# A local attention stack: cosine products read from PSUM, a third projection bank, and steps of three engines moved

## The chip, the cores and the metric

The kernel runs on one core of one Trainium2 chip. The core has a matrix engine (TensorE, PE in the profile), a vector engine (VectorE, DVE), a scalar engine (ScalarE, ACT), a general engine (GpSimd, POOL) and queues that start transfers (here SyncE's, SP). Each engine runs its own instruction stream in order; semaphores join the streams. The metric is the time of one execution on the device, in microseconds.

## What is computed

The input is x of shape 4 x 1024 x 128. Four sublayers follow one another, each as x + layernorm(sublayer(layernorm(x))). The first is causal attention with 16 heads, the third attention whose logits are a product of two low-rank scores, the fourth rotary attention with a mixture of eight experts. The second, the local stack, is what this case is about. It has six layers, each of them:

```
x = attn_layer(shift_tokens(x), Wqkv, q_scale, k_scale, Wo) + x
x = ffn_layer(shift_tokens(x), g, b, W1, b1, W2, b2) + x

attn_layer: q, k, v = split(x @ Wqkv)            # 16 heads of 64
    q = l2norm(q) * q_scale;  k = l2norm(k) * k_scale
    q = q * cos * scale + rotate_half(q) * sin * scale
    k = k * cos / scale + rotate_half(k) * sin / scale
    windows of 32 queries see their own and the previous window of keys, masked
    return softmax(8 q k^T) v @ Wo
ffn_layer: a, gate = split(layernorm(x) @ W1 + b1);  return (a * gelu(gate)) @ W2 + b2
```

`shift_tokens` moves half of the channels by one token. All of it is in float32.

## The kernel before

`local_stack` works through 24 passes (6 layers x 4 batches), each of 8 tiles of 128 tokens. It is pipelined over tiles: in step s of a pass an engine works on tile `a` (projections, rotation, norms), on the tile before it `b1` (transposed queries and keys, scores, maxima, exponentials) and on the one before that `b2` (transposed probabilities, mix with the values, output projection, residual). The feed-forward takes four tiles together (a group `g`) and is spread over four steps, the stages: stage 0 transposes x and takes moments, stage 1 transposes the normalized rows and makes the gate's three products and Gelus, stage 2 the other three products, stage 3 the second product (`w2`) and the settling of the stream. With 8 tiles a pass there are two groups, 48 in all.

What sets the order is written by hand: each engine has a function `step` that issues its parts for one step, and each part waits on semaphores (`need`). The parts:

- TensorE, `project_(now, j)` L1623: x (`xsT`) times a sixth of Wqkv, 512 columns, into one bank of PSUM `pA`; j 0 and 1 are queries, 2 and 3 keys, 4 and 5 values. `feed_up(now, f)` L1723 uses the same banks. `BANK` (L1447) deals the banks out in the order p0 to p4, feed-forward products if any, p5, and `wait_bank` makes a product wait for the reader of what the bank held before: `raw_ready` (ScalarE's copy) for j 0 to 3, `v_copied` for 4 and 5, the Gelu or the hidden product for the feed-forward.
- TensorE, others: `turn_weights` L1632 (transposed probabilities), `turn_qk` L1654, `mix` L1642 (probabilities times values, 128 small products into `pS`), `turn_att` L1667, `scores` L1677 (mask and 128 small products into `pS`), `attend_out` L1694 (output projection, 8 pairs accumulated into `pO`), `feed_first` L1703 (stage 0, 1: transposes into `pF`; stage 3: `w2`). All transposes but those of the feed-forward go through `pT[0]` and `pT[1]`, four heads' pairs each.
- ScalarE: `evict` L1785 copies a projection from `pA` to `raw` in SBUF, `square` L1792 squares it, `copy_weights`, `copy_qk`, `copy_att` empty `pT`, `value` L1813 copies values, `gelu` L1819, `exponentials` L1824 (two halves of eight instructions), `fetch` L1777 reads the next tile from the stream. A Gelu needs its table loaded (L1859) and the exponential's loaded again after it (L1866).
- VectorE: `cosine(a, j)` L1910 multiplies a projection by a table into `qk`; `squares` L1927 sums the squares, `roots` L1933 turns sums to reciprocal norms in eight small instructions, `add_turned` L1956 adds the rotated part, `maxima` L1962, `total` L1900, `normalize` L1918 (mix result from `pS` times reciprocals into `att`), `residual` L1968, `moments` L1980, `center` L1991, `hidden` L1998, `settle_tile` L2005.
- GpSimd: `rotate` L1578 (two multiplications of halves of `raw` by sines into `rot`), `scale` L1592 (`qk` by the reciprocal norms), the tail of keys L1607 and the power for the feed-forward's norm L1613.
- SyncE's queue copies value windows (L1512, L1515), sixteen transfers a tile.

## Time and profile before

| | |
|---|---|
| median of three runs | 7331.09 us (7322.0 to 7331.83) |
| profiled execution | 7332.8 us, span 7331.1 us |
| TensorE / VectorE / ScalarE / GpSimd busy, share of the span | 85% / 74% / 55% / 33% |
| mean granted TensorE clock | 0.925 of full speed |
| cosine products L1915, 768 of them | 1022.6 us |
| projections L1629 | 1190.3 us |

Shares are over the whole span, which holds four sublayers with different limits; a stage has to be read by itself. Busy time of a pipelined TensorE is not TensorE at its peak. In a timeline row the first number is the start, the second the length, and a bracket at the end tells how long the engine had been idle and what released it.

### The profile page before, as it was taken

Reading aid. Unit: us, or ns where it says so; the run is one execution under the profiler, and the core shown is the slowest. Engines: PE = TensorE matmul, PEld = TensorE weight load, DVE = VectorE, ACT = ScalarE, POOL = GpSimd, SP = SyncE. Lnnn points to the kernel's source line nnn. Section 1 sums busy time; section 2 is a strip of 40 time slices with the busy share of each in tenths; the row PEclk is TensorE's granted clock in tenths of the full one; section 3 lists DMA queues with packets and bytes.
Section 4 is the critical chain, followed back from the end, with each engine's and each line's share of the span. In section 5 each row is a group of like instructions: output and inputs, shape, how many; then the busy total and the mean of one; then the engine's idle time right before and its main releaser. Section 6 shows DMA issues by size and latency. Waiting matters only on the chain. (4 is left out here: it accounts for less than half of the span.)

```text
span 7331.1 us, 213811 instructions
## 1 busy us (share of the span) xinstructions
PE 6201.0 (85%) x80192; PEld 3648.3 (50%) x80192; DVE 5455.3 (74%) x9914; ACT 4049.9 (55%) x8862; POOL 2425.2 (33%) x1545
## 2 busy tenths in 40 slices
PE   6888688888888888888888888868999768888898
PEld 3333355555555555555555555533444433334555
DVE  6655699898998899889889989876555565564444
ACT  3444476667666766676667666654434334443222
POOL 1000355555555555555555555510000000000000
PEclk8888799999999999999999999989999878888999
DMA  2010122222222222222222222223222120001000
GB/s 67 28 30 27 40 54 54 55 69 55 55 66 58 55 57 69 52 55 63 60 54 55 66 58 55 54 92 104 65 69 52 48 54 27 26 26 33 1 0 12
DMA packets 326499, 370.06 MB, mean 50 GB/s; under 512 B 80208, under 2 KB 219600, under 8 KB 325584
## 3 DMA queue, kind: packets, MB, share of 16 engines
q1 hardware_dynamic: 325584, 357.87, 19.1%
q8 instruction: 573, 9.39, 0.6%
...
## 5 line engine op out<-in xcount | busy, mean ns | idle before, releaser
L1588 POOL TENSOR_TENSOR rot_local<-raw_local,tab_local 128x512 f32<-128x512 f32 x768 | 1282.3, 1691 | 380.1 <-ACT raw_local L1790 366.2
L1629 PE MATMUL pA_local<-wqkv_local,xsT_local 128*128 128x512 f32 x2304 | 1190.3, 619 | 107.4 <-ACT vt_local L1817 58.6
L1596 POOL TENSOR_TENSOR qk_local<-qk_local,inv_local 128x1024 f32<-128x1024 f32 x384 | 733.3, 1910 | 1082.6 <-DVE inv_local L1954 899.9
L1915 DVE TENSOR_TENSOR qk_local<-raw_local,tab_local 128x512 f32<-128x512 f32 x768 | 1022.6, 1351 | 2.6 <-ACT raw_local L1790 2.6
L1830 ACT ACTIVATE pr_local<-pS_local,mx_local 128x64 f32<-128x64 f32 x3072 | 676.6, 350 | 388.8 <-DVE mx_local L1966 388.8
L1960 DVE TENSOR_TENSOR qk_local<-qk_local,rot_local 128x1024 f32<-128x1024 f32 x384 | 661.8, 1724 | 6.0
L1790 ACT ACTIVATE raw_local<-pA_local 128x512 f32<-128x512 f32 x768 | 454.7, 641 | 351.2 <-PE pA_local L1629 343.8
L832 DVE TENSOR_REDUCE peaks_low_rank<-ring_low_rank 128x1 f32<-128x512 f32 (+3 forms) x608 | 399.7, 663 | 333.1 <-PE ring_low_rank L717 218.3
L920 ACT ACTIVATE prob_low_rank<-s_low_rank 128x1024 f32<-128x1024 f32 (+3 forms) x384 | 310.9, 811 | 493.6 <-PE s_low_rank L770 266.7
L832 DVE TENSOR_REDUCE peaks_rope<-ring_rope 128x1 f32<-128x512 f32 (+3 forms) x608 | 376.5, 659 | 257.9 <-PE ring_rope L717 213.1
L832 DVE TENSOR_REDUCE peaks_mha<-ring_mha 128x1 f32<-128x512 f32 (+3 forms) x608 | 376.5, 659 | 254.8 <-PE ring_mha L717 212.3
L1629 PEld LDWEIGHTS pA_local<-wqkv_local,xsT_local 128*128 128x128 f32 x2304 | 365.7, 193 | 371.0 <-issue 178.9
L920 ACT ACTIVATE prob_rope<-s_rope 128x1024 f32<-128x1024 f32 (+3 forms) x384 | 306.6, 812 | 386.3 <-PE s_rope L766 208.5
L920 ACT ACTIVATE prob_mha<-s_mha 128x1024 f32<-128x1024 f32 (+3 forms) x384 | 306.7, 812 | 383.6 <-PE s_mha L766 205.3
L1795 ACT ACTIVATE sq_local<-raw_local 128x512 f32<-128x512 f32 x768 | 489.6, 638 | 0.0
L1663 PEld LDWEIGHTS pT_local<-ident,qk_local 128*128 128x128 f32 x3072 | 393.1, 152 | 169.9 <-issue 151.8
L1930 DVE TENSOR_REDUCE ssq_local<-sq_local 128x16 f32<-128x1024 f32 x384 | 464.2, 1209 | 0.0
L1663 PE MATMUL pT_local<-ident,qk_local 128*128 128x128 f32 x3072 | 442.6, 291 | 7.3 <-POOL qk_local L1596 6.1
L1700 PEld LDWEIGHTS pO_local<-aoT_local,wo_local 128*128 128x128 f32 x3072 | 371.0, 192 | 73.2 <-issue 68.1
L766 PE MATMUL s_low_rank<-q_low_rank,k_low_rank 96*128 96x512 bf16 (+7 forms) x1536 | 376.3, 334 | 30.9 <-DMA q_low_rank<-npkT_low_rank 30.7
L714 PE MATMUL ring_low_rank<-k_low_rank,q_low_rank 96*128 96x512 bf16 (+3 forms) x1536 | 367.7, 333 | 20.2 <-DMA k_low_rank<-scratch_low 20.2
L1700 PE MATMUL pO_local<-aoT_local,wo_local 128*128 128x128 f32 x3072 | 381.5, 277 | 0.3 <-issue 0.2
...
## 6 DMA issues: line engine op xcount, KB each, us to landing
...
k_low_rank<-scratch_low SPq DMA_DIRECT2D x128, 128.0 KB
...
```

What stands on the lines that cost most here:

```text
L832: dve.reduce_max(peaks[:, part, h:h + len(segs), qt % CH], src[:, 0:len(segs) * wide].rearrange("p (a b) -> p a b", b=wide), AX.X).then_in ...
L920: act.activation(prob[s % 4][:, :, off:CW], s2[s % 2][:, :, off:CW], ACT.Exp).then_inc(exped.sem, 1)
L1588: ins_ = pool.tensor_tensor(ro[:, :, m * half:(m + 1) * half], rw[:, :, (1 - m) * half:(2 - m) * half], sine, ALU.mult)
L1596: pool.tensor_tensor(part, part, inv[:, m, :].unsqueeze(2).broadcast_to([P, H, DH]), ALU.mult).then_inc(scaled[m].sem, 1)
L1629: pe.matmul(bank_of(now, "p", j)[:], xsT[a.s % 4][:, 0:P], wqkv[:, j * CW:(j + 1) * CW], start=True, stop=True) \
L1663: ins_ = pe.transpose(pT[p // 4][:, p % 4, :], src[:, p, :], c.ident[:])
L1700: ins_ = pe.matmul(pO[:, 0:P], wo[:, p, :], aoT[:, p, :], start=p == 0, stop=p == HP - 1)
L1795: act.activation(sq[:, j, :], raw[:, j, :], ACT.Square).then_inc(sq_ready.sem, 1)
L1830: ins_ = act.activation(pr[:, p, h, :], pS[:, h, p, :], ACT.Exp, bias=mx[:, h * HP + p:h * HP + p + 1])
L1915: dve.tensor_tensor(qk[a.s % 2][:, j, :].rearrange("p (h d) -> p h d", d=DH), raw[:, j, :].rearrange("p (h d) -> p h d", d=DH), table, ALU ...
L1930: dve.reduce_sum(ssq[:, m, :], sq[:, 2 * m:2 * m + 2, :].rearrange("p a (h d) -> p (a h) d", d=DH), AX.X) \
L1960: dve.tensor_tensor(q, q, rot[:, 2 * m:2 * m + 2, :], ALU.add).then_inc(added[m].sem, 1)
```

## The change

1. `pA` has three banks in place of two; the bank order is dealt modulo 3. To make room, `pO` is gone: the output projection accumulates into `pT[1][:, 0, :]`, waits for both halves of `aoT` before its first product, and the residual reads it there. `turn_weights` therefore waits for the previous residual before it writes `pT[1]`.
2. `cosine` reads the projection from its bank in PSUM and no longer from `raw`. It still waits for `raw_ready`. A bank of j 0 to 3 is free once the product is done (`u_ready`), and `evict` drops its own wait on `u_ready`. GpSimd and the squares still read `raw`.
3. TensorE's order: the feed-forward transposes of stage 0 and 1 go from ahead of the transposed queries to behind the transposed keys; the first two feed-forward products go behind `turn_att`; the last value projection goes from the step's end to behind the scores, ahead of `w2` and of the output projection.
4. ScalarE's order: the copy of the normalized rows goes behind the third square; the Gelus and their tables go behind `copy_att`; the second value copy goes ahead of both halves of the exponentials.

```diff
@@ -1378,10 +1378,9 @@
         stats, work = sb("stats", [P, CH, 6]), sb("work", [P, 9, CH])
         xn1, xnT = sb("xn1", [P, CH, D]), sb("xnT", [P, CW])
         gate = sb("gate", [P, NF, CW])
-        pA = [ps(f"pA{n}", [P, CW]) for n in range(2)]
+        pA = [ps(f"pA{n}", [P, CW]) for n in range(3)]
         pS = ps("pS", [P, 2, HP, DH])
         pT = [ps(f"pT{n}", [P, CH, P]) for n in range(2)]
-        pO = ps("pO", [P, CW])
         pF = ps("pF", [P, CW])
 
         G = lambda n, k=1: c.new_signal(n, k)
@@ -1447,8 +1446,8 @@
         FULL = [(s, k, j) for s in range(TB) for k, j in [("p", j) for j in range(5)] +
                 ([("f", f) for f in range(NF)] if s % 4 == 3 else [("f", NF + f) for f in range(NF)] if s % 4 == 0 else []) +
                 [("p", 5)]]
-        BANK = {item: i % 2 for i, item in enumerate(FULL)}
-        assert len(FULL) % 2 == 0
+        BANK = {item: i % 3 for i, item in enumerate(FULL)}
+        assert len(FULL) % 3 == 0
 
         def bank_of(now, kind, j):
             return pA[BANK[(now.s, kind, j)]]
@@ -1463,7 +1462,7 @@
                     continue
                 there = now.spot if k <= at and s == now.s else now.spot.back((now.s - s) % TB)
                 if kind_ == "p":
-                    unit, sig, count = there, (raw_ready, v_copied)[j_ // QKC], j_ % QKC + 1
+                    unit, sig, count = there, (u_ready, v_copied)[j_ // QKC], j_ % QKC + 1
                 else:
                     unit, sig, count = feed(there)[1], (gelu_ready, hid_ready)[j_ // NF], j_ % NF + 1
                 if unit is None or not unit.exists():
@@ -1635,6 +1634,8 @@
                         need(pe, exp_ready, b2, 2)
                     if p % 4 == 0:
                         need(pe, aoT_ready, b2, p // 4 + 1 - 2)
+                    if p == 4:
+                        need(pe, x1_ready, b2, 0)
                     ins_ = pe.transpose(pT[p // 4][:, p % 4, :], pr[:, p, :, :].rearrange("p a d -> p (a d)"), c.ident[:])
                     if p % 4 == 3:
                         ins_.then_inc(PT_done.sem, 1)
@@ -1695,9 +1696,9 @@
                 need(pe, wo_in, Layer(b2.layer), 16)
                 need(pe, x1_ready, b2, 0)
                 for p in range(HP):
-                    if p % 4 == 0:
-                        need(pe, aoT_ready, b2, p // 4 + 1)
-                    ins_ = pe.matmul(pO[:, 0:P], wo[:, p, :], aoT[:, p, :], start=p == 0, stop=p == HP - 1)
+                    if p == 0:
+                        need(pe, aoT_ready, b2, 2)
+                    ins_ = pe.matmul(pT[1][:, 0, :], wo[:, p, :], aoT[:, p, :], start=p == 0, stop=p == HP - 1)
                 ins_.then_inc(wo_done.sem, 1)
 
             def feed_first(now):
@@ -1739,8 +1740,6 @@
                     turn_weights(b2)
                 if a:
                     project_(now, 2)
-                if now.g and now.stage < 2:
-                    feed_first(now)
                 if b1:
                     turn_qk(b1, 0)
                 if b2:
@@ -1749,24 +1748,26 @@
                     project_(now, 3)
                 if b1:
                     turn_qk(b1, 1)
+                if now.g and now.stage < 2:
+                    feed_first(now)
                 if a:
                     project_(now, 4)
                 wide = now.g and now.stage in (1, 2)
+                if b2:
+                    turn_att(now)
                 if wide:
                     feed_up(now, 0)
                     feed_up(now, 1)
-                if b2:
-                    turn_att(now)
                 if b1:
                     scores(b1)
                 if wide:
                     feed_up(now, 2)
+                if a:
+                    project_(now, 5)
                 if now.g and now.stage == 3:
                     feed_first(now)
                 if b2:
                     attend_out(b2)
-                if a:
-                    project_(now, 5)
 
             walk(pe, step)
 
@@ -1786,7 +1787,6 @@
                 a = now.a
                 need(act, proj, a, j + 1)
                 need(act, rot_ready, a, j // 2 + 1 - 2)
-                need(act, u_ready, a, j + 1 - QKC)
                 act.activation(raw[:, j, :], bank_of(now, "p", j)[:], ACT.Copy).then_inc(raw_ready.sem, 1)
 
             def square(a, j):
@@ -1840,10 +1840,6 @@
                 if a:
                     evict(now, 2)
                     square(a, 0)
-                if g and now.stage == 1:
-                    need(act, nT_done, g, 1)
-                    need(act, ffn_in, Layer(g.layer), 16 * 6)
-                    act.activation(xnT[:], pF[:], ACT.Identity, scale=gain[:], bias=shift_[:]).then_inc(xnT_ready.sem, 1)
                 if b1:
                     copy_qk(b1, 0)
                 if a:
@@ -1853,24 +1849,26 @@
                     copy_qk(b1, 1)
                 if a:
                     square(a, 2)
+                if g and now.stage == 1:
+                    need(act, nT_done, g, 1)
+                    need(act, ffn_in, Layer(g.layer), 16 * 6)
+                    act.activation(xnT[:], pF[:], ACT.Identity, scale=gain[:], bias=shift_[:]).then_inc(xnT_ready.sem, 1)
+                if a:
                     value(now, 0)
                     square(a, 3)
-                if g and now.stage == 1:
-                    act.preload_act_table(ACT.Gelu)
-                    gelu(now, 0)
-                    gelu(now, 1)
                 if b2:
                     copy_att(b2)
                 if g and now.stage == 1:
-                    gelu(now, 2)
+                    act.preload_act_table(ACT.Gelu)
+                    for f in range(NF):
+                        gelu(now, f)
                     act.preload_act_table(ACT.Exp)
                 if a and (now.s < TB - 1 or more):
                     fetch(Tile_(a.n, a.s + 1) if now.s < TB - 1 else Tile_(a.n + 1, 0), later)
-                if b1:
-                    exponentials(b1, 0)
                 if a:
                     value(now, 1)
                 if b1:
+                    exponentials(b1, 0)
                     exponentials(b1, 1)
 
             b1_ = b1
@@ -1907,13 +1905,14 @@
                 need(dve, totd, b2, 1)
                 dve.reciprocal(tot[:], tot[:]).then_inc(inv_ready.sem, 1)
 
-            def cosine(a, j):
+            def cosine(now, j):
+                a = now.a
                 need(dve, raw_ready, a, j + 1)
                 if j == 0:
                     need(dve, k_turned, a, 2 - 4)
                 table = tab[:, a.s, 2 * (j // 2), :].unsqueeze(1).broadcast_to([P, CW // DH, DH])
                 dve.tensor_tensor(qk[a.s % 2][:, j, :].rearrange("p (h d) -> p h d", d=DH),
-                                  raw[:, j, :].rearrange("p (h d) -> p h d", d=DH), table, ALU.mult).then_inc(u_ready.sem, 1)
+                                  bank_of(now, "p", j)[:].rearrange("p (h d) -> p h d", d=DH), table, ALU.mult).then_inc(u_ready.sem, 1)
 
             def normalize(b2):
                 need(dve, pv_done, b2, 1)
@@ -1972,10 +1971,10 @@
                 need(dve, xsT_ready, b2, 1)
                 need(dve, x2_done, b2.group(), 0 if s == CH - 1 else -1)
                 held = xsT[s % 4]
-                dve.tensor_tensor(x1[k][LO, at:at + P], pO[LO, 0:P], held[LO, 0:P], ALU.add)
+                dve.tensor_tensor(x1[k][LO, at:at + P], pT[1][LO, 0, :], held[LO, 0:P], ALU.add)
                 if s == CH - 1:
-                    dve.tensor_tensor(x1[1][HI_, 0:1], pO[HI_, P - 1:P], held[HI_, P:P + 1], ALU.add)
-                dve.tensor_tensor(x1[k][HI_, at + 1:at + P + 1], pO[HI_, 0:P], held[HI_, 1:P + 1], ALU.add).then_inc(x1_ready.sem, 1)
+                    dve.tensor_tensor(x1[1][HI_, 0:1], pT[1][HI_, 0, P - 1:P], held[HI_, P:P + 1], ALU.add)
+                dve.tensor_tensor(x1[k][HI_, at + 1:at + P + 1], pT[1][HI_, 0, :], held[HI_, 1:P + 1], ALU.add).then_inc(x1_ready.sem, 1)
 
             def moments(g):
                 need(dve, xt_done, g, 1)
@@ -2019,15 +2018,15 @@
                 if g and now.stage == 1:
                     center(g)
                 if a:
-                    cosine(a, 0)
-                    cosine(a, 1)
+                    cosine(now, 0)
+                    cosine(now, 1)
                 if b2_:
                     normalize(b2_)
                 if a:
-                    cosine(a, 2)
+                    cosine(now, 2)
                     squares(a, 0)
                     add_turned(a, 0)
-                    cosine(a, 3)
+                    cosine(now, 3)
                     squares(a, 1)
                 if g and now.stage == 2:
                     hidden(now, 0)
```

## Rows read from the trace of the kernel before

**Rows 1.** Windows: length, busy us of PE, PEld, DVE, ACT, POOL; clock; local stack.

```profile
855.00:4805.00 3950.00, 3400.54 (x62517) 2253.64 (x62517) 3532.70 (x5688) 2727.39 (x7016) 2288.27 (x1397) 0.97 0.23 58
```

**Rows 2.** Windows view, same columns: five tiles, from maximum to maximum.

```profile
3014.00:3037.00 23.00, 17.76 (x319) 11.48 (x319) 19.70 (x42) 15.95 (x38) 12.79 (x8) 0.93 0.23 56
3037.00:3056.90 19.90, 17.70 (x326) 11.21 (x325) 18.50 (x26) 14.99 (x38) 11.50 (x7) 1.00 0.22 54
3056.90:3075.20 18.30, 17.78 (x327) 11.80 (x327) 17.92 (x25) 12.82 (x35) 11.84 (x7) 1.00 0.22 54
3075.20:3094.20 19.00, 16.70 (x336) 12.02 (x336) 17.14 (x28) 12.82 (x35) 11.82 (x7) 1.00 0.24 59
3094.20:3119.00 24.80, 18.71 (x319) 12.06 (x318) 20.19 (x42) 16.00 (x38) 12.75 (x8) 0.86 0.21 51
```

**Rows 3.** Tile and line views, VectorE: duration min/median/max in ns, first and last start.

```profile
L1915 DVE TENSOR_TENSOR qk_local<-raw_local,tab_local x768: 676/1446/2389, 861.0 to 4742.9; 128x512 f32<-128x512 f32 x192
...
L1960 DVE TENSOR_TENSOR qk_local<-qk_local,rot_local x384: 1207/1232/2594, 865.9 to 4750.7; 128x1024 f32<-128x1024 f32 x192
...
L1922 DVE TENSOR_TENSOR att_local<-pS_local,tot_local x384: 679/688/694, 897.6 to 4772.2; 128x512 f32<-128x512 f32 x192
```

**Rows 4.** Page, costliest groups: busy us, mean ns, idle before.

```profile
L1915 DVE TENSOR_TENSOR qk_local<-raw_local,tab_local 128x512 f32<-128x512 f32 x768 | 1022.6, 1351 | 2.6 <-ACT raw_local L1790 2.6
```

**Rows 5.** Waits view, 1500 to 4500 us: us in total, times, longest.

```profile
PE pF_local L1714 <- DVE xn_local L1994: 153.8, 37, 4.4
...
PE pS_local L1650 <- issue: 51.8, 37, 1.8
...
PE pS_local L1689 <- issue: 39.6, 52, 1.6
```

**Rows 6.** Lines view, ScalarE, 1500 to 4500 us: busy us, mean ns.

```profile
L1859 ACT ACT_TABLE_LOAD x36 | 46.2, 1283 | 0.7
```

**Rows 7.** Timeline, TensorE, one round: start us, us, line, output and inputs.

```profile
3062.79 1.09 PE L1638 MATMUL pT_local<-ident,pr_local 128*128 128x128 f32 x8 [0.52 <-ACT pr_local L1830]
...
3065.55 1.60 PE L1650 MATMUL pS_local<-v_local,PT_local 64*32 64x64 f32 x128
...
3067.07 1.12 PE L1629 MATMUL pA_local<-wqkv_local,xsT_local 128*128 128x512 f32 x2
...
3072.78 2.84 PE L1720 MATMUL pF_local<-gate_local,w_local 128*128 128x512 f32 x6
...
3075.45 1.95 PE L1700 MATMUL pO_local<-aoT_local,wo_local 128*128 128x128 f32 x16
...
3077.24 2.84 PE L1629 MATMUL pA_local<-wqkv_local,xsT_local 128*128 128x512 f32 x6
```

**Rows 8.** Timeline, VectorE, the round from 3075.25 us; same columns.

```profile
3075.25 1.27 DVE L1966 TENSOR_REDUCE mx_local<-pS_local 128x8 f32<-128x512 f32 x2
...
3078.37 0.74 DVE L2009 SCALAR_TENSOR_TENSOR stream<-pF_local,b_local,x_local 64x512 f32 x1
...
3080.62 1.23 DVE L1960 TENSOR_TENSOR qk_local<-qk_local,rot_local 128x1024 f32<-128x1024 f32 x1
...
3087.31 1.29 DVE L1922 TENSOR_TENSOR att_local<-pS_local,tot_local 128x512 f32<-128x512 f32 x2 [1.25 <-PE pS_local L1650]
...
3091.38 1.77 DVE L1915 TENSOR_TENSOR qk_local<-raw_local,tab_local 128x512 f32<-128x512 f32 x1
...
3094.20 1.27 DVE L1966 TENSOR_REDUCE mx_local<-pS_local 128x8 f32<-128x512 f32 x2
```

**Rows 9.** Timeline: VectorE's moments, sum and centring, and before them ScalarE's exponentials.

```profile
3060.99 1.75 ACT L1830 ACTIVATE pr_local<-pS_local,mx_local 128x64 f32<-128x64 f32 x8
...
3100.23 0.89 DVE L1985 BATCH_NORM_STATS2 stats_local<-pF_local 128x6 f32<-128x128 f32 x4
...
3102.12 1.22 DVE L1903 TENSOR_REDUCE tot_local<-pr_local 128x16 f32<-128x1024 f32 x1
...
3103.55 1.27 DVE L1994 TENSOR_SCALAR xn_local<-pF_local,work_local 128x128 f32<-128x128 f32 x4
```

## The prediction

> **What bounds the kernel now.** I read the windows view first. The local stack takes 3950 us of the 7331.1 us span, and the change touches nothing else. In it VectorE is busy 3532.7 us (89%), TensorE 3400.5 (86%), ScalarE 2727.4 (69%) and GpSimd 2288.3 (58%) [rows 1]. So no engine has more than 14% to give, and a cut of one of them is soon stopped by the next. The same view, cut at each start of the row maxima (L1966), shows the round of one tile. Four rounds make a group with one feed-forward. I name a round by the stages it joins: 0 to 1 takes 23.0 or 24.8 us, 1 to 2 19.9, 2 to 3 18.3, 3 to 0 19.0 [rows 2]. A group is 80.2 or 82.0 us by that, and I take the mean, 81.1; 48 groups make 3893 us, which leaves 57 us of the 3950 for filling and draining. VectorE fills 17.1 to 18.5 us of the last three kinds of round, so it sets them, and in the first it idles 3.3 to 4.6 us.
>
> Then the durations. A cosine product has a minimum of 676 ns and a median of 1446; the normalization, which reads PSUM and has one SBUF tensor, lies between 679 and 694 ns in all 384 cases [rows 3]. Both treat 128x512 elements. The spread of the first comes from operations on GpSimd at the same time: the adds of rotated halves, also with two SBUF tensors, go from 1207 to 2594 ns [rows 3]. In the waits view TensorE stands 153.8 us over 37 groups, 4.2 us each, ahead of the transposes of the normalized rows (L1714), which wait for the centring [rows 5]. That is the idle time of round 0 to 1, and the only rounds with a granted clock under 1.00 are these: 0.93 and 0.86 [rows 2].
>
> **The change, part by part.** My sum is a walk along one round from a maximum M to the next, for each kind, since the edits act on each other. The steps, start to start:
> TensorE [rows 7]: probability transposes to the mix 2.76 us (3062.79 to 3065.55), to the mix's end 4.28, from there through projection 3, key transposes, projection 4, output transposes and scores 5.71 (3067.07 to 3072.78), so 9.99 in all. The second feed-forward product takes 2.67, the output projection 1.79, and three projections 2.84, or 0.95 each. The mask and the scores at the end of the 5.71 are that less four steps of about 0.9, so 2.1.
> VectorE [rows 8]: maxima and roots 3.1 (3075.25 to 3078.37); settling two halves of 0.74 each, 1.5, which leaves 0.75 of the 2.25 up to 3080.62 for the residual; adding rot 1.14 free and 2.5 when GpSimd's scaling holds it. Normalization to the next maxima is 6.89, with the fourth cosine taking 1.77 in place of 0.68. Moments take 1.9, sum and reciprocal 1.4, centring 1.2 [rows 9].
> ScalarE: a half of the exponentials 1.75 [rows 9], a table load 1.28 [rows 6], a copy or Gelu 0.6 to 0.7.
>
> Cosines from PSUM (768): each falls from its mean of 1.351 us [rows 4] to about 0.69, the row of the normalization. In a round the first two then take 1.4 us and the stretch from normalization to maxima 5.8. The durations saved add up to (1.351 - 0.688) x 768 = 509 us, but not all of it is on the path. By minimum and normalization median a free PSUM product costs 12 ns more than a free SBUF one, 9 us over 768, which I leave in the bounds. The Trainium skill, "VectorE: DVE Perf Modes", Specifications, says that VectorE sits closer to SBUF, which speaks against this edit; the row shows 12 ns of it, and by that the forecast would be 9 us later at most.
>
> Third bank: a bank is now free after the cosine, not after ScalarE's copy. Projection 3 waits for cosine 0, projection 4 for cosine 1. These lie before the normalization on VectorE, and projection 3 behind the mix, so only round 0 to 1, where moments and centring come first, has projection 3 late. Queued behind it are key transposes, projection 4, output transposes and scores. In stages 1 and 2 the second feed-forward projection waits for cosine 3. The output projection's new wait (the residual, ahead of the fifth probability transpose) is over at M+3.9, and at M+6.4 with a settling, against transposes from M+5.3 and M+7.3: hidden by two projections. ScalarE's dropped wait for the product was no cost.
>
> Moved transposes of the normalized rows: the 4.2 us wait goes, since the mix and the key transposes now cover it. Moved last value product and copy: exponentials start after them, at M+1.7 and not at M+0.7. SyncE's eight window transfers behind that copy are wanted by the mix two rounds later, some 35 us, so a shift of 1 to 2 us in their start costs nothing; without that cover it would be those 1 to 2 us. Gelus, moved behind the output copies, finish later by about 2 us.
>
> Round 0 to 1. VectorE: 3.1 + 0.75 + 2.5 + 1.9 + 1.4 + 1.2 + 1.4 = 12.2 to the normalization, then 5.8 less the last sum of squares (1.1) = 16.9 to the end of cosine 3; TensorE adds 0.95 and 2.1: 20.0. TensorE's own path (mix ended at M+9.6, projection 3 at M+11.5) ends earlier.
> Round 1 to 2. ScalarE from M: the last feed-forward projection 1.0, Gelu 0.7, table 1.3, fetch 0.35, value copy 0.6, exponentials 3.5 = 7.5. TensorE to the mix's end 4.3, VectorE to cosine 3's end 4.7, then 0.95 and 2.1: 19.5.
> Round 2 to 3. Projections 1.9 and a copy 0.7, exponentials 3.5 = 6.1, mix 4.3, then 5.8: 16.2.
> Round 3 to 0. TensorE without a stop: 2.67 + 1.79 + 2.84 + 9.99 + 0.45 for the moved transposes of x = 17.7.
> These are without the pauses in which TensorE waits for nothing shown: (51.8 + 39.6) / 148 = 0.6 us a tile within mix and scores [rows 5]. With 0.6 each, half of it in round 0 to 1 where the mix has slack, they are 20.3, 20.1, 16.8 and 18.3. I add 0.4 in round 0 to 1 for an add caught behind a rotation, a third of the gap from 1.2 to 2.5, and 0.2 of hand-overs over the rest: 76.1 for a group.
> Before it is 81.1, so 5.0 a group, 240 us over 48. The profiled execution lasted 7332.8 us (span 7331.1 and 1.7 around it), the median of three is 7331.09, so the two bases are the same, and the forecast is **7092 us**. Round 0 to 1 brings 3.2 of it (20.7 for a mean of 23.9), round 2 to 3 1.4, round 3 to 0 0.6; round 1 to 2 loses 0.2 to 0.3.
>
> Bounds. If the pauses fall into the new waits and no add is caught, a group is 73.4 to 74 us: some 350 us gained, 6980. If adds are caught in each round (up to 1.3 more each by [rows 3]) and exponentials slip by another copy, a group is 80: 53 us gained, 7280.
>
> **The rivals.**
> (1) All of VectorE's saving arrives. For it: VectorE sets three rounds of four. Then the whole 509 us go, 6824. Against it: TensorE's walk alone needs 17.7 us in round 3 to 0, where now 19.0 are taken. 5%.
> (2) Slower, by the clock. TensorE gets new waits in three of four rounds: up to 1.9 us for projection 3, 1.8 for the exponentials in round 1 to 2, and short ones before the second feed-forward projection. If they dropped the granted clock from 2.4 to 1.2 GHz as the wait of 4.2 us does (0.86 of a 24.8 us round is 7 us at the lower level), each such stretch would cost about 3 us, since a 7 us stretch does the work of 3.5. Three a group are 9 to 10 us, against 5.0 gained: 48 x 4.5 = 216 us slower, 7549. It decides from two such stretches a group. Against it: round 3 to 0 has 2.3 us without TensorE work, round 1 to 2 2.2, and both were granted 1.00 [rows 2]. The Trainium skill, "TensorE: Matmul & The Clock Gate", HAM oscillation, tells of waits in a loop that throttle the clock each time around; here the fall stands in rounds 0 to 1 alone, so by that rule too the removal of the long wait speaks for the change. 7%.
> (3) The cosines gain nothing because they stay blocked through their table operand in SBUF. Then round 0 to 1 is 20.7 and 1.4 more for the blocked pair, 22.1 for 23.9, and the others stay: 1.8 us a group, 86 us, 7247. Against it: the normalization's 694 ns maximum with its reciprocals in SBUF. 5%.
> (4) The delays on ScalarE (value product, Gelus) and the wait for cosine 3 eat all of it: 5 us a group, 7333, within 0.2% (14.7 us, about what a measurement of this kernel can tell from no change) or just beyond. 5%, of which 3 within.
>
> **How the numbers follow.** The forecast with its bounds, 6980 to 7280, has 78%; rival 1 has 5%, 2 7%, 3 5%, 4 5%. Rival 3 lies inside the bounds, so 83% would, less a few for errors of the walk that pass them: the range is 6980 to 7280. Faster is 78 + 5 + 5 = 0.88, the same 0.03, slower 7 + 2 = 0.09.
>
> **What would show it.** Right: cosines near 0.69 us with a small spread; no TensorE wait at L1714's transposes and a clock near 1.00 in all rounds; VectorE waiting for the scores in rounds 0 to 1 and 1 to 2; round 3 to 0 full on TensorE; round lengths near 20.7, 20.2, 16.9 and 18.4. GpSimd's rotations are shorter. Wrong: a clock under 0.95 in several rounds, cosines over 1 us, the value product or the Gelus holding the exponentials for more than 8 us after the maxima, or adds mostly above 2 us.

## The result, and the profile after

| | before | after |
|---|---|---|
| median | 7331.46 us of four (7322.0 to 7336.17) | 7172.2 us of four (7151.57 to 7175.4) |
| profiled execution, span | 7332.8, 7331.1 us | 7172.17, 7170.4 us |
| local stack, windows view | 3950 us | 3785 us |
| mean granted TensorE clock | 0.925 | 0.929 |

The ratio is 0.9776 [0.9761, 0.9792]: 159 us faster where 240 were forecast. The whole gain lies in the local stack, and its windows row of after answers to [rows 1] (same columns):

```profile
855.00:4640.00 3785.00, 3326.59 (x62487) 2246.11 (x62488) 3054.01 (x5671) 2721.40 (x7009) 2060.42 (x1398) 0.97 0.25 60
```

VectorE's busy time fell by 479 us (3532.7 to 3054.0), the stage by 165. Two thirds of what VectorE was given have become idle time of VectorE: it was busy 89% of the stage and now is 81%, while TensorE went from 86% to 88%. The page's rows of the costliest groups answer to [rows 4] and show where the 479 come from:

```profile
L1587 POOL TENSOR_TENSOR rot_local<-raw_local,tab_local 128x512 f32<-128x512 f32 x768 | 1100.3, 1456 | 341.2 <-ACT raw_local L1790 327.5
...
L1959 DVE TENSOR_TENSOR qk_local<-qk_local,rot_local 128x1024 f32<-128x1024 f32 x384 | 692.5, 1803 | 5.9
...
L1914 DVE TENSOR_TENSOR qk_local<-pA_local,tab_local 128x512 f32<-128x512 f32 x768 | 510.1, 684 | 15.2 <-ACT raw_local L1790 10.6
```

The cosine products (L1915 before, L1914 now) went from 1022.6 us to 510.1. The adds (L1959) took some of it back, 692.5 us for 661.8 before. The line view of VectorE, which answers to [rows 3], shows both: no cosine is blocked any more, and the adds have a median of 1784 ns where it was 1232.

```profile
L1914 DVE TENSOR_TENSOR qk_local<-pA_local,tab_local x768: 629/683/699, 861.4 to 4586.1; 128x512 f32<-128x512 f32 x192
...
L1959 DVE TENSOR_TENSOR qk_local<-qk_local,rot_local x384: 1214/1784/2593, 866.9 to 4595.3; 128x1024 f32<-128x1024 f32 x192
```

Where the rest went, the waits view of after tells (1500 to 4400 us; total, times, longest). It answers to [rows 5]:

```profile
DVE att_local L1921 <- PE pS_local L1651: 195.4, 111, 3.9
DVE mx_local L1965 <- PE pS_local L1690: 167.1, 110, 3.5
...
PE pA_local L1628 <- DVE qk_local L1914: 86.3, 37, 3.1
...
PE pS_local L1651 <- issue: 56.0, 39, 1.9
...
PE pA_local L1628 <- issue: 47.9, 18, 3.6
PE pS_local L1690 <- issue: 47.5, 49, 1.4
...
PE pA_local L1731 <- DVE qk_local L1914: 22.3, 33, 1.5
```

VectorE now stands 362 us ahead of the mix and of the scores (before, 112.5 and 54.1 in the same stretch). TensorE's wait for the centring, 153.8 us up to 4500 us before, is gone. In its place stand 86.3 us in 37 waits, 2.3 a group, in which a projection waits for a cosine to release its bank, and 47.9 us in 18 cases, 2.7 each, ahead of projections for nothing that the profile shows.

The windows view cut at the starts of the maxima, which answers to [rows 2], covers one pass, eight tiles. The order of the rows is 0 to 1, 1 to 2, 2 to 3, 3 to 0, twice:

```profile
3002.20:3024.40 22.20, 18.49 (x328) 12.74 (x327) 18.24 (x41) 16.03 (x38) 11.36 (x8) 0.92 0.24 59
3024.40:3046.70 22.30, 19.09 (x326) 12.56 (x326) 15.39 (x26) 15.30 (x38) 10.43 (x7) 0.92 0.22 53
3046.70:3065.20 18.50, 15.73 (x322) 10.72 (x323) 14.89 (x26) 12.69 (x35) 10.53 (x7) 1.00 0.21 51
3065.20:3082.30 17.10, 17.10 (x330) 11.88 (x330) 14.55 (x27) 12.93 (x35) 10.51 (x7) 1.00 0.23 57
3082.30:3103.20 20.90, 17.33 (x328) 11.49 (x328) 18.20 (x40) 15.70 (x38) 11.36 (x8) 1.00 0.29 71
3103.20:3123.80 20.60, 17.70 (x326) 11.32 (x327) 15.03 (x26) 14.97 (x38) 10.56 (x7) 1.00 0.21 50
3123.80:3139.60 15.80, 15.35 (x322) 10.76 (x322) 14.87 (x26) 12.69 (x35) 10.35 (x7) 1.00 0.21 52
3139.60:3159.30 19.70, 18.12 (x333) 12.27 (x333) 15.63 (x29) 13.03 (x35) 10.59 (x8) 1.00 0.25 61
```

The two groups of a pass issue the same work but for one thing: in every fourth step 0 VectorE also makes a layer's tables (L1889 and L1892, about 4.8 us). This pass has none, and yet its rounds differ from their twins by up to 2.7 us. The first round of 3 to 0 is full on TensorE (17.10 of 17.10). The second row has TensorE busy 19.09 us where its twin, the sixth, has 17.70 for as many matmuls, at a clock of 0.92. So I number the rounds by their step in the pass (0 to 7; the rows above are steps 7, 0, 1, 2 and 3 to 6), and give their mean lengths over 15 to 20 passes for every kernel, worked out from the starts of the maxima in the timeline:

| step | 0 | 1 | 2 | 3 | 4 | 5 | 6 | 7 | pass |
|---|---|---|---|---|---|---|---|---|---|
| joins stages | 1-2 | 2-3 | 3-0 | 0-1 | 1-2 | 2-3 | 3-0 | 0-1 | |
| before | 20.6 | 19.1 | 19.2 | 23.2 | 19.9 | 18.4 | 18.4 | 24.2 | 162.9 |
| after | 22.0 | 18.6 | 17.1 | 20.9 | 20.6 | 15.8 | 19.8 | 21.8 | 156.5 |
| cos_raw | 21.6 | 18.4 | 18.2 | 20.6 | 18.5 | 18.3 | 18.0 | 20.6 | 154.1 |
| bank_held | 23.1 | 18.6 | 18.2 | 23.2 | 21.9 | 18.3 | 17.9 | 23.9 | 165.2 |
| old_order | 23.8 | 19.3 | 18.1 | 24.0 | 21.0 | 16.0 | 20.3 | 25.1 | 167.6 |
| raw_old | 21.0 | 18.7 | 19.2 | 23.0 | 19.8 | 18.3 | 17.8 | 22.8 | 160.6 |
| cos_only | 24.6 | 20.2 | 19.9 | 27.9 | 23.2 | 19.4 | 21.3 | 27.8 | 184.2 |
| feed_early | 22.0 | 18.9 | 17.3 | 23.5 | 20.6 | 15.7 | 19.3 | 24.7 | 162.0 |
| value_late | 22.4 | 19.1 | 18.0 | 21.1 | 20.9 | 16.0 | 20.9 | 22.0 | 160.5 |
| loop_at7 | 20.7 | 17.5 | 17.3 | 21.1 | 20.5 | 15.8 | 19.4 | 20.6 | 152.8 |
| loop_at2 | 20.7 | 18.8 | 19.0 | 21.2 | 20.5 | 15.8 | 19.3 | 21.9 | 157.0 |
| hybrid_cos3 | 20.0 | 17.4 | 17.5 | 19.6 | 19.0 | 16.2 | 18.9 | 19.9 | 148.4 |

The timeline of TensorE in after shows what stands between step 7 and step 0 (start, length, idle time before in brackets):

```profile
3009.61 1.73 PE L1651 MATMUL pS_local<-v_local,PT_local 64*32 64x64 f32 x128
3013.45 1.13 PE L1628 MATMUL pA_local<-wqkv_local,xsT_local 128*128 128x512 f32 x2 [2.12 <-DVE qk_local L1914]
...
3023.90 0.33 PE L1690 MATMUL pS_local<-kT_local,qT_local 64*32 64x64 f32 x12 [1.14 <-issue]
...
3025.98 1.95 PE L1701 MATMUL pT_local<-aoT_local,wo_local 128*128 128x128 f32 x16
3030.82 2.91 PE L1628 MATMUL pA_local<-wqkv_local,xsT_local 128*128 128x512 f32 x4 [2.89 <-issue]
...
3033.52 1.83 PE L1639 MATMUL pT_local<-ident,pr_local 128*128 128x128 f32 x8
...
3058.20 0.33 PE L1651 MATMUL pS_local<-v_local,PT_local 64*32 64x64 f32 x10 [1.55 <-issue]
...
3064.45 0.60 PE L1690 MATMUL pS_local<-kT_local,qT_local 64*32 64x64 f32 x36 [0.76 <-issue]
...
3106.65 1.98 PE L1628 MATMUL pA_local<-wqkv_local,xsT_local 128*128 128x512 f32 x4
3110.33 1.09 PE L1639 MATMUL pT_local<-ident,pr_local 128*128 128x128 f32 x8 [1.70 <-ACT pr_local L1830]
```

The first projections of step 0 follow the output projection with nothing to wait for, and TensorE stands idle for 2.89 us. Then they take 2.91 us, at a granted clock of 0.61 (3032 to 3036 us); the same four products take 1.98 in the twin round of step 4. In the twin round TensorE then waits 1.70 us for the exponentials (L1639). Here it does not, as they are done by then. So of the 3.8 us that the stop and the slower products take (2.89 + 0.93) some 2.1 come on top. Between the output projection and the first projections lies the end of the body of the kernel's loop over passes: TensorE jumps back there, once a pass. The kernel before has the same place:

```profile
3121.50 1.02 PE L1629 MATMUL pA_local<-wqkv_local,xsT_local 128*128 128x512 f32 x2
3123.66 1.98 PE L1629 MATMUL pA_local<-wqkv_local,xsT_local 128*128 128x512 f32 x4 [1.13 <-issue]
3126.05 1.09 PE L1638 MATMUL pT_local<-ident,pr_local 128*128 128x128 f32 x8 [0.42 <-ACT pr_local L1830]
```

There 1.13 us were idle, at full speed on both sides, and TensorE had to wait for exponentials behind it anyway. Read at every pass from 1500 to 4450 us, the stop is 1.1 to 1.9 us long in before, 18 times, and never are the products behind it slower than 1.98. In after it is 1.5 to 1.8 us in 4 passes, with 1.98 behind it, and 2.7 to 3.6 us in 15, with 2.5 to 3.6 us for the products behind it in 14 of them.

Step 0 of after varies from 20.1 to 24.0 us, where step 4 lies between 20.3 and 20.9. The rounds with a layer's tables have to be set apart first: five of after (22.4 to 24.0) and five of before (22.1 to 22.6, against 19.8 to 20.2 without). So before, the stop cost nothing that shows: without tables step 0 took 19.95 us in the mean, as step 4 did. The 14 rounds of after without tables are 20.1 to 20.2 us long behind the four short stops, 20.7 behind one of 2.91 us with a clock of 1.00, and 22.2 to 23.0 behind nine of 2.7 to 3.6 us, all with a mean clock of 0.92 or 0.93. cos_raw, a kernel of the next section, agrees: without tables 20.0 and 20.1 us behind stops of 3.0 us with a clock of 1.00, 21.0 to 21.8 with 0.92. Most of what the stop costs in step 0 is thus the lower clock behind it. Two rounds of after, the long stop at full clock first (the row from 3024.40 above is one at 0.92):

```profile
1617.00:1637.70 20.70, 17.47 (x326) 11.56 (x326) 15.06 (x26) 15.08 (x38) 10.43 (x7) 1.00 0.22 53
2869.60:2889.80 20.20, 17.51 (x326) 11.34 (x325) 15.20 (x26) 14.86 (x38) 10.44 (x7) 1.00 0.26 63
```

I had not weighed this stop. Its like, the pauses in the mix and the scores, I had counted as an even 0.6 us a tile, and they have fixed places too. In the passes of after TensorE pauses about 1.5 us in the mix and 1.0 in the scores of step 1, 1.6 in the mix of step 6 and 1.1 in the scores of step 4, and not at all in the mix and scores of steps 2, 3 and 5. That goes with the two pairs of twins that differ most, 18.6 and 15.8 us (steps 1 and 5), 19.8 and 17.1 (steps 6 and 2). The trace also records transfers of a kind that it calls instruction. Its view of the queues for 1500 to 4400 us has (packets, MB, share of 16 engines):

```profile
q8 instruction: 425, 6.96, 1.1%
```

These are 16 KB each and take 1.2 us in the mean. All 86 pauses of over 0.2 us in mix and scores end 1.2 to 1.6 us behind the end of such a transfer, as do all 85 of before; of random instants 6% lie so. One starts at 3055.5 and ends at 3056.6, and the pause in the mix of step 1 ends at 3058.2. The stops at the jump end 1.8 to 2.8 us behind one. Instructions that reach TensorE late would fit; no run changed that by itself.

### The profile page after: what moved, and what is told of

Its sections match the earlier page's. It is cut to its first block and busy times, and to the rows that moved or that the text cites. A ratio compares the mean times of both kernels' runs of the same rounds, so it can differ in the third digit from the quotient of the medians.

```text
span 7170.4 us, 213352 instructions
## 1 busy us (share of the span) xinstructions
PE 6129.2 (85%) x80192; PEld 3640.5 (51%) x80192; DVE 4983.9 (70%) x9914; ACT 4048.0 (56%) x8862; POOL 2196.9 (31%) x1545
## 3 DMA queue, kind: packets, MB, share of 16 engines
q1 hardware_dynamic: 325584, 357.87, 19.6%
## 5 line engine op out<-in xcount | busy, mean ns | idle before, releaser
L1628 PE MATMUL pA_local<-wqkv_local,xsT_local 128*128 128x512 f32 x2304 | 1224.4, 628 | 188.3 <-DVE qk_local L1914 113.2
L1587 POOL TENSOR_TENSOR rot_local<-raw_local,tab_local 128x512 f32<-128x512 f32 x768 | 1100.3, 1456 | 341.2 <-ACT raw_local L1790 327.5
L1959 DVE TENSOR_TENSOR qk_local<-qk_local,rot_local 128x1024 f32<-128x1024 f32 x384 | 692.5, 1803 | 5.9
L1830 ACT ACTIVATE pr_local<-pS_local,mx_local 128x64 f32<-128x64 f32 x3072 | 647.7, 369 | 4.6 <-DVE mx_local L1965 3.7
L1628 PEld LDWEIGHTS pA_local<-wqkv_local,xsT_local 128*128 128x128 f32 x2304 | 381.5, 196 | 366.9 <-issue 226.5
L1914 DVE TENSOR_TENSOR qk_local<-pA_local,tab_local 128x512 f32<-128x512 f32 x768 | 510.1, 684 | 15.2 <-ACT raw_local L1790 10.6
L1664 PEld LDWEIGHTS pT_local<-ident,qk_local 128*128 128x128 f32 x3072 | 378.0, 147 | 231.0 <-issue 212.2
L1929 DVE TENSOR_REDUCE ssq_local<-sq_local 128x16 f32<-128x1024 f32 x384 | 464.8, 1210 | 20.9 <-ACT sq_local L1795 20.8
L1817 ACT ACTIVATE vt_local<-pA_local 128x512 f32<-128x512 f32 x384 | 229.9, 599 | 417.8 <-PE pA_local L1628 413.9
L1921 DVE TENSOR_TENSOR att_local<-pS_local,tot_local 128x512 f32<-128x512 f32 x384 | 247.2, 686 | 254.8 <-PE pS_local L1651 254.8
L1701 PEld LDWEIGHTS pT_local<-aoT_local,wo_local 128*128 128x128 f32 x3072 | 373.2, 192 | 91.8 <-issue 91.8
```

Source lines behind the costliest of these rows:

```text
L1587: ins_ = pool.tensor_tensor(ro[:, :, m * half:(m + 1) * half], rw[:, :, (1 - m) * half:(2 - m) * half], sine, ALU.mult)
L1628: pe.matmul(bank_of(now, "p", j)[:], xsT[a.s % 4][:, 0:P], wqkv[:, j * CW:(j + 1) * CW], start=True, stop=True) \
L1664: ins_ = pe.transpose(pT[p // 4][:, p % 4, :], src[:, p, :], c.ident[:])
L1830: ins_ = act.activation(pr[:, p, h, :], pS[:, h, p, :], ACT.Exp, bias=mx[:, h * HP + p:h * HP + p + 1])
L1914: dve.tensor_tensor(qk[a.s % 2][:, j, :].rearrange("p (h d) -> p h d", d=DH), bank_of(now, "p", j)[:].rearrange("p (h d) -> p h d", d=DH), ...
L1929: dve.reduce_sum(ssq[:, m, :], sq[:, 2 * m:2 * m + 2, :].rearrange("p a (h d) -> p (a h) d", d=DH), AX.X) \
```

## The experiments

All kernels compute the whole of the reference. Differences between kernels are taken from the ratios to the kernel before, each times 7331 us, as the runs were made beside several sets of runs of before.

**What the cosines' source is worth under the new orders.** cos_raw is the changed kernel with the source back in SBUF and the banks freed by ScalarE's copy; the third bank and all moves stay.

```diff
-    unit, sig, count = there, (u_ready, v_copied)[j_ // QKC], j_ % QKC + 1
+    unit, sig, count = there, (raw_ready, v_copied)[j_ // QKC], j_ % QKC + 1
@@ evict
+                need(act, u_ready, a, j + 1 - QKC)
@@ cosine
-                  bank_of(now, "p", j)[:].rearrange("p (h d) -> p h d", d=DH), table, ALU.mult)
+                  raw[:, j, :].rearrange("p (h d) -> p h d", d=DH), table, ALU.mult)
```

> The changed kernel (7172 us) with its cosine products reading the SBUF copy again and banks freed by that copy; third bank and all moves stay. Theory (the products free of GpSimd's operations carry most of the gain): the blocked pair comes back ahead of the normalization (1.4 us) in the round into stage 1, and the blocked fourth one (1.1 us) in three rounds, 4 to 5 us a group of four rounds, 48 groups: 7360 to 7410 us, no gain left over the kernel before. Rival (the moves carry it, VectorE has room now): 7200 to 7250 us.

Measured: 7107.07 us (7086.21 to 7116.01), ratio 0.9695 [0.9679, 0.9711]. Both expectations missed, and on the same side: the kernel is 59 us **faster** than the changed one, though its cosines take 1020.6 us again. Its waits view for VectorE (same columns as above) shows why it can be:

```profile
DVE att_local L1922 <- PE pS_local L1651: 52.5, 37, 3.8
...
DVE mx_local L1966 <- PE pS_local L1690: 6.2, 12, 1.2
```

and its windows view, 1500 to 4400 us:

```profile
1500.00:4400.00 2900.00, 2589.33 (x48993) 1736.90 (x48991) 2740.76 (x4449) 2140.27 (x5490) 1811.23 (x1092) 0.99 0.25 62
```

VectorE is busy 94.5% (2740.8 of 2900) and hardly waits for TensorE, 59 us where it is 362 in after. With its banks free at ScalarE's copy TensorE runs ahead, and what it finishes early in one round helps the next. Step 4 takes 18.5 us for 20.6, and the timeline shows the lead at the end of one such round: TensorE's scores ended at 3066.6 us, and VectorE got to their maxima 1.6 us later, without a wait.

```profile
3064.92 1.72 PE L1690 MATMUL pS_local<-kT_local,qT_local 64*32 64x64 f32 x128
...
3068.22 1.27 DVE L1966 TENSOR_REDUCE mx_local<-pS_local 128x8 f32<-128x512 f32 x2
```

Only steps 2 and 5 are longer than in after, as VectorE is the bound there.

**The same question, split.** bank_held reads the copy in SBUF, and holds the bank until the product is done all the same, so it has the cost of the PSUM version without its gain.

```diff
@@ cosine (bank still released by u_ready)
-                  bank_of(now, "p", j)[:].rearrange("p (h d) -> p h d", d=DH), table, ALU.mult)
+                  raw[:, j, :].rearrange("p (h d) -> p h d", d=DH), table, ALU.mult)
@@ evict
+                need(act, u_ready, a, j + 1 - QKC)
```

> The changed kernel with cosine products reading the SBUF copy, while a bank is still free only after the product, as if it were read there. It tells apart what the PSUM read costs, against 7107 (copy read, bank free early) and 7172 (PSUM read, bank held). Theory (the cost is TensorE's wait for held banks): VectorE has its blocked products and TensorE its waits, slower than both, 7220 to 7320 us. Rival (the cost is something else in the PSUM read, the hold is free): 7107 us.

Measured: 7356.94 us (7353.93 to 7368.99), ratio 1.0055 [1.0034, 1.0076]. Waits of TensorE, 1500 to 4400 us:

```profile
PE pA_local L1628 <- DVE qk_local L1915: 106.7, 39, 3.3
PE pA_local L1731 <- DVE qk_local L1915: 104.0, 80, 2.3
```

Holding the banks costs 264 us (1.0055 - 0.9695 = 0.0360), and reading from PSUM then gives 205 back (1.0055 - 0.9776 = 0.0279). So the two halves of this edit are both large, and its sum here is a loss. The theory had the hold as the cost and is right in that; its size went beyond the expected range.

**The edit alone.** cos_only is the kernel before with cosines from PSUM, two banks, `pO`, and the orders of before.

```diff
@@ against the kernel before
-    unit, sig, count = there, (raw_ready, v_copied)[j_ // QKC], j_ % QKC + 1
+    unit, sig, count = there, (u_ready, v_copied)[j_ // QKC], j_ % QKC + 1
-                need(act, u_ready, a, j + 1 - QKC)
-                  raw[:, j, :].rearrange("p (h d) -> p h d", d=DH), table, ALU.mult)
+                  bank_of(now, "p", j)[:].rearrange("p (h d) -> p h d", d=DH), table, ALU.mult)
```

> The kernel before (7331 us) with one part alone: cosine products from PSUM, a bank free after the product, two banks, old orders. Theory: the third projection now waits for the first product, and the query transposes and the mix stand behind it, so the mix ends about 2 us later than in the changed kernel and every round loses that; products near 0.69 us, time 7350 to 7500 us. Rival (VectorE's busy time sets the rounds, TensorE has slack): VectorE saves 2.7 us a tile, 6900 to 7100 us.

Measured: 7836.5 us (7812.92 to 7839.94), ratio 1.0687 [1.067, 1.0705], 504 us slower than before and beyond the expected range. The waits view names the bank:

```profile
PE pA_local L1629 <- DVE qk_local L1915: 316.2, 124, 5.8
```

**The moves.** old_order is the changed kernel with TensorE's and ScalarE's orders of before; raw_old is the same with the cosines from SBUF as in cos_raw, so nothing is left of the change but the third bank and the output projection in `pT[1]`.

```diff
@@ step of TensorE (ScalarE's order goes back likewise)
                     project_(now, 2)
+                if now.g and now.stage < 2:
+                    feed_first(now)
...
-                if now.g and now.stage < 2:
-                    feed_first(now)
...
-                if b2:
-                    turn_att(now)
                 if wide:
                     feed_up(now, 0)
                     feed_up(now, 1)
+                if b2:
+                    turn_att(now)
...
-                if a:
-                    project_(now, 5)
...
                     attend_out(b2)
+                if a:
+                    project_(now, 5)
```

> The changed kernel with the orders of TensorE and ScalarE put back as before; third bank, products from PSUM and the output projection in the transposes' bank stay. Theory: TensorE's wait of 4 us for the centring comes back in the round into stage 1, which costs 1.5 to 2.5 us a group there, and the second feed-forward projection no longer keeps the scores back: 7200 to 7290 us. Rival (the moves were the gain): 7320 us or more. Second rival (the moves cost what they bring): 7170 us.

> The kernel before with the third bank and the output projection in the transposes' bank, cosine products from the SBUF copy, old orders: the fourth corner of a square with the kernels whose medians were 7172 (PSUM, new orders), 7107 (SBUF, new orders) and 7407 (PSUM, old orders). Theory (PSUM reads hold the banks and cost some 70 us under either order, the moves bring some 230 under either): 7310 to 7350 us, as the kernel before. Rival (the third bank alone is worth something): 7280 us or less.

Measured: old_order 7406.97 us (7403.03 to 7420.62), ratio 1.0104 [1.0087, 1.0121]; raw_old 7263.4 us (7258.17 to 7274.01), ratio 0.9909 [0.9893, 0.9926]. Both times the rival was right: the moves were the gain, and the third bank is worth something by itself. The five kernels make a table of ratios:

| | two banks, old orders | three banks, old orders | three banks, new orders |
|---|---|---|---|
| cosines from SBUF | 1 (before) | 0.9909 (raw_old) | 0.9695 (cos_raw) |
| cosines from PSUM | 1.0687 (cos_only) | 1.0104 (old_order) | 0.9776 (after) |

Read along the upper row, the third bank (with the output projection's move to `pT[1]`, which was not run alone) gives 67 us and the moves 157. Along the lower it gives 427 and 240: bank and moves are worth most where a bank is held long. Down each column PSUM as the source costs 504, 143 and 59 us. It never gains with all four products treated alike.

**Which move.** feed_early takes back the move of the feed-forward transposes and the copy behind them, value_late that of the last value projection and copy.

```diff
@@ feed_early, TensorE; ScalarE's copy to xnT goes ahead of copy_qk(b1, 0)
                     project_(now, 2)
+                if now.g and now.stage < 2:
+                    feed_first(now)
...
-                if now.g and now.stage < 2:
-                    feed_first(now)
```

> The changed kernel (7172 us) with the feed-forward transposes of stages 0 and 1 and ScalarE's copy of them back ahead of the transposed queries and keys. Theory (this move carries most of what the moves bring, since TensorE again waits some 4 us for the centring ahead of the mix): the rounds into stage 1 go from 21.4 to about 24 us, 7260 to 7330 us. Rival (the value product's move and the Gelus' carry it): 7170 to 7220 us.

```diff
@@ value_late, TensorE
-                if a:
-                    project_(now, 5)
...
                     attend_out(b2)
+                if a:
+                    project_(now, 5)
@@ value_late, ScalarE
                 if b1:
                     exponentials(b1, 0)
+                if a:
+                    value(now, 1)
+                if b1:
                     exponentials(b1, 1)
```

> The changed kernel with the last value projection back at the end of TensorE's step and its copy back between the halves of the exponentials. Theory (the instruction pause of about 2.9 us ahead of the first projection of a pass belongs to the jump of the loop, wherever that projection stands): the pause stays, time within 30 us of 7172. Rival (the late projection covered the pause before): the round through the jump falls by 1 to 2 us and the others by up to 1, 7080 to 7130 us.

Measured: feed_early 7287.89 us (7283.38 to 7302.49), ratio 0.9945 [0.9928, 0.9962], so this move is worth 124 us (0.9945 - 0.9776). TensorE's wait is back, at the length that it had in [rows 5]:

```profile
PE pF_local L1715 <- DVE xn_local L1992: 157.2, 36, 4.9
```

It stands in the 0 to 1 rounds: steps 3 and 7 take 23.5 and 24.7 us, all others are within 0.5 of after. value_late 7245.12 us (7241.41 to 7262.84), ratio 0.9887 [0.9871, 0.9904]: 81 us slower. Theory (no difference) and rival (a gain) both missed. The stop at the loop's end did not shrink with it (52.7 us in 18 cases), so the place of this projection does not set its length. What the move brings is spread over all steps, 0.2 to 1.1 us each in the table. The parts don't add up to the 240 of all moves; the Gelus' share and that of `turn_att` weren't run alone.

**The stop at the loop's end.** Two kernels keep the changed one as it is and only cut TensorE's loop elsewhere: the loop body starts at step 7 or at step 2 of a pass, with the steps left over ahead of and behind the loop.

```diff
-            walk(pe, step)
+            def walk_shifted(eng, step):
...
+                for s in range(7):
+                    step(Now(1, s))
+                with eng.Fori(1, NB - 1) as n:
+                    for s in range(7, TB):
+                        step(Now(n, s))
+                    for s in range(7):
+                        step(Now(n + 1, s))
...
+            walk_shifted(pe, step)
```

> The changed kernel with TensorE's loop cut between steps 6 and 7 of a pass, not between 7 and 0; same instructions in the same order. Theory (the 2.9 us ahead of the first projection belong to the jump of the loop): the pause stands in step 7, the round into stage 1, where TensorE has about 2 us to spare; step 0 falls from 22.0 to about 20.5 us as its twin step 4, step 7 grows by at most 1: 7130 to 7160 us. Rival (the pause belongs to that place of the schedule, not to the jump): both steps stay, 7172.

> The changed kernel with TensorE's loop cut between steps 1 and 2, so that the jump falls into a round into stage 0, which TensorE fills without a stop (17.1 us). Theory (jump): step 0 falls to 20.5 us, step 2 grows by the whole pause of about 3 us: 7180 to 7220 us. Rival (place, not jump): 7172, both steps as they were.

Measured: loop_at7 7090.36 us (7081.66 to 7101.85), ratio 0.9673 [0.9656, 0.9691]; loop_at2 7179.98 us (7171.07 to 7189.81), ratio 0.9792 [0.9776, 0.9809]. The first gains 76 us, more than expected. The second is at the edge of its range and can't be told from the changed kernel (0.9776 [0.9761, 0.9792]). The stop moves with the cut. Timeline of TensorE in loop_at7, step 7:

```profile
3111.02 1.95 PE L1701 MATMUL pT_local<-aoT_local,wo_local 128*128 128x128 f32 x16
3115.33 1.98 PE L1628 MATMUL pA_local<-wqkv_local,xsT_local 128*128 128x512 f32 x4 [2.36 <-issue]
```

and of loop_at2, step 2:

```profile
3074.97 1.98 PE L1628 MATMUL pA_local<-wqkv_local,xsT_local 128*128 128x512 f32 x4 [1.62 <-issue]
```

So the stop belongs to the jump. In loop_at7 it is 1.8 to 2.7 us long, and the products behind it are slow in 10 of 19 passes, so it has neither gone nor become harmless to the clock. What has changed is its cover: in a 0 to 1 round VectorE has moments and centring to do ahead of its first product, and TensorE's stop passes beside them. The waits view bears that out: projections wait 21.4 us for a cosine to release their bank, where it was 86.3. Steps 7, 0 and 1 are 1.2, 1.3 and 1.2 us shorter than in after. Step 0 has a clock of 1.00 throughout. Step 1 has a reason of its own: the pause in its mix, 1.5 us in every pass of after, is gone, and one of 1.5 us stands in the mix of step 3, which grew by only 0.2. Moving the jump moved that pause too, and how the 76 us divide between the two is not shown. In loop_at2 the stop is 1.1 to 1.9 us, with one slow pass of 19, and costs 1.8 us in step 2, a 3 to 0 round that TensorE fills; step 0 gains 1.3.

**Both corrections, and a mixture.** raw_loop7 is cos_raw with the loop cut at step 7.

> The changed kernel with cosine products from the SBUF copy (7107 us alone) and TensorE's loop cut between steps 6 and 7 (7090 alone). Theory (two separate costs, held banks and the loop's jump in an uncovered place): they add, 7107 less some 75, 7020 to 7050 us, step 0 at 18.5 us as step 4. Rival (with VectorE at its limit again the jump no longer shows): 7090 to 7107.

Measured: 7075.81 us (7075.1 to 7101.59), ratio 0.9679 [0.9654, 0.9705], not to be told from cos_raw's 0.9695. It lies outside both expected ranges, nearer to the rival's: the two gains don't add. That fits with VectorE as the bound in cos_raw, with a TensorE that has slack to hide its stop; it wasn't tested further. Nor did step 0 fall to 18.5 us: it takes 20.2, of which the rounds with a layer's tables (23.0) make a part; without them it is 19.4.

So the source should be chosen for each product: PSUM where VectorE is the bound, the copy where TensorE waits for the bank. hybrid_loop7 reads the copy for products 0, 1 and 3 of stage 1 and for product 3 of stage 2, and PSUM otherwise. hybrid_cos3 moves product 3 next to product 2, so that its bank is free sooner, and reads the copy only for products 0 and 1 of stage 1, which stand behind moments and centring. Both have the loop cut at step 7.

```diff
@@ hybrid_cos3, against the changed kernel (and the loop as in loop_at7)
+        def from_psum(s, j):
+            return (s - 2) % 4 != 1 or j > 1
...
-    unit, sig, count = there, (u_ready, v_copied)[j_ // QKC], j_ % QKC + 1
+    unit, sig, count = there, (u_ready if from_psum(s, j_) else raw_ready, v_copied)[j_ // QKC], j_ % QKC + 1
@@ evict
+                need(act, u_ready, a, j + 1 - QKC)
@@ cosine
+                source = bank_of(now, "p", j)[:] if from_psum(now.s, j) else raw[:, j, :]
@@ VectorE's step
                     cosine(now, 2)
+                    cosine(now, 3)
                     squares(a, 0)
                     add_turned(a, 0)
-                    cosine(now, 3)
                     squares(a, 1)
```

> Products from PSUM except where TensorE was seen to wait for a held bank: in stage 1 products 0, 1 and 3, in stage 2 product 3 read the SBUF copy and free the bank early; loop cut at step 7. Theory (PSUM reads help where no product of TensorE waits, rounds into stages 3 and 0 at 15.8 and 17.2 us, and cost elsewhere): below 7030, 6960 to 7010 us. Rival (faster rounds of VectorE alone only move the wait to the mix and the scores, since TensorE no longer runs ahead): 7030 to 7060 us, no better than the SBUF copy throughout.

> The mixed version (6995 us: products from PSUM except where TensorE waits, loop cut at step 7) with product 3 taken from PSUM in every stage and put directly behind product 2 on VectorE, ahead of two sums and an add; products 0 and 1 of stage 1 still read the SBUF copy. Theory (its bank is then free before TensorE wants it for the second feed-forward projection, and VectorE saves 0.7 to 1.1 us in the rounds into stages 1 and 2): 6950 to 6990 us. Rival (the add, now 0.6 us later, is caught behind GpSimd's second rotation, and product 3 may wait for ScalarE's copy): 6995 to 7050 us.

Measured: hybrid_loop7 6994.54 us (6987.39 to 6999.53), ratio 0.9554 [0.9535, 0.9573]; hybrid_cos3 **6984.22 us** (6978.41 to 6990.58), ratio 0.9518 [0.9502, 0.9534], 4.8% faster than before and the best of all; the two intervals barely part, so the last step is small. Both lie in their expected ranges. TensorE's waits in hybrid_cos3, 1500 to 4400 us:

```profile
PE pA_local L1631 <- issue: 43.7, 19, 2.6
...
PE pA_local L1631 <- DVE qk_local L1934: 3.3, 4, 1.0
```

The waits for a bank are gone (3.3 us for 108.6 in after), the stop at the jump is as long as ever and covered. The line view of VectorE has the price of the choice, both sources in one kernel:

```profile
L1934 DVE TENSOR_TENSOR qk_local<-pA_local,tab_local x672: 628/680/696, 864.4 to 4402.9; 128x512 f32<-128x512 f32 x168
L1934 DVE TENSOR_TENSOR qk_local<-raw_local,tab_local x96: 949/1468/1771, 912.2 to 4399.5; 128x512 f32<-128x512 f32 x96
```

96 products with a median 0.8 us longer are 76 us of VectorE's time, placed where TensorE would otherwise wait for VectorE.

## Why the prediction was right, and where it was not

The direction and the range held. The size was 159 us of 240, and the account of where the gain comes from was wrong, so that the time fell into the range is luck in part.

- **Cosines at 0.69 us: right** (0.684, spread 629 to 699 ns), and with them 512 us of durations for my 509. Adds "mostly above 2 us" did not come, but the 0.4 us for one caught add in the 0 to 1 rounds only was too little: their mean rose from 1.724 to 1.803 us, with a median of 1.784.
- **GpSimd's rotations shorter: right**, 1456 ns in the mean, with a median of 1276 ns where it was 1719.
- **The wait for the centring goes: right.** L1715 waits for it twice in the whole run. feed_early shows it to be worth 124 us, the largest part of the gain with one edit.
- **Projection 3 late in the 0 to 1 rounds, at most 1.9 us: right in place, a little long in size**, 2.3 us a group in the waits and 2.12 in the timeline.
- **The round lengths:** my walk had 20.7, 20.2, 16.9 and 18.4 for 0 to 1, 1 to 2, 2 to 3 and 3 to 0. The means of the two twins are 21.4, 21.3, 17.2 and 18.45, 78.3 a group for my 76.1. Of the 2.2 us too much that I had promised, 0.7 lie in 0 to 1 and 1.1 in 1 to 2. My base of 81.1 was 0.35 under the mean of all passes, 81.45, which takes as much off the gap: the rounds it was taken from have none of a layer's tables. 48 x (2.2 - 0.35) = 89 us, against a gap of 81.
- **The term that was sized wrong** is "(51.8 + 39.6) / 148 = 0.6 us a tile", halved in 0 to 1. It spread pauses evenly that have fixed places, and it left out the third row of the kind, the stop of TensorE ahead of the first projections of a pass, which stood in the waits view of before (25.6 us in 18 cases) and was no part of my rows. After the change it is 47.9 us in 18, 2.7 us each, uncovered at the head of a 1 to 2 round, and the clock falls behind it in 14 of 19 passes. All three kinds together are 151.4 us in 148 tiles, 1.0 us a tile, and the stop comes once a pass, at one place. loop_at7 moves the stop under cover and takes 7090.4 us. That this is the forecast to 2 us is luck, since the walk had other errors. That the place of the jump is worth 76 us is shown; how much of it is the stop itself and how much the pause that moved with it is not.
- **"Clock near 1.00 in all rounds": wrong** for two rounds of eight, steps 7 and 0 at 0.92 in the pass shown (0.92 and 0.95 over all). Before, it was two of eight as well, the 0 to 1 rounds at 0.93 and 0.86 [rows 2]. The fall in step 7 stands behind the 2.12 us wait for a cosine, that in step 0 behind the 2.89 us stop, each the mechanism of rival 2. But step 3 has the same wait for a cosine and kept 1.00 in that pass (0.98 over all), the other rounds kept 0.99 or more, and rival 2 wanted three stretches a group.
- **The third bank** I weighed only as a cost, by its release after the cosine. Both halves of that were wrong in size. The bank brings 67 us with the banks freed as before, and the later release costs 264 us under the new orders. That TensorE can then run ahead fits both (in raw_old VectorE waits 24.4 us for the scores, 54.1 before). I found the two projections that it would hold up, but took the walk's slack for granted elsewhere: a hold of a bank also takes away the lead that TensorE gains in one round and uses in the next, and a walk that starts each round anew from M can't see a lead.
- **The gain's source.** My walk takes 1.1 us off every round behind the normalization (6.89 to 5.8) for the cosines, and more ahead of it. The table of ratios says that the moves and the bank bring 224 us together and the cosines' source takes 59 back. A forecast whose wrong terms happen to offset each other misleads whoever keeps one part of the change: cosines from PSUM alone made the kernel 504 us slower.
- **The last value product** I thought free of effect on the path but for the exponentials' delay; it brings 81 us. Only that it brings them is shown, not by which wait.
- **A slip without effect:** the residual behind a settling is over at M+5.4 by [rows 8] (3080.62 less 3075.25), not at M+6.4. The wait stays hidden either way.

Of the rivals none came. Rival 3 had it right that the cosines' source brings nothing, and for the wrong reason, as no product is blocked. The Trainium skill, "VectorE: DVE Perf Modes", Specifications, says that VectorE is closer to SBUF. The products' own rows hardly show it: the median from PSUM is 683 ns, the minimum from SBUF 676 to 678. The loss is in the bank's hold.

Open: why TensorE's stop at the jump is 1.1 to 1.9 us long in one kernel and up to 3.6 in another (the mean is 1.7 in cos_only, 2.0 in raw_old, 2.9 in old_order and in cos_raw, so neither the cosines' source nor the new orders set it by themselves); whether late instructions make the pauses in mix and scores, as their distance from the instruction transfers suggests; and what each of the smaller moves is worth alone.
